# Final layer norm of a sandwich block: from a separate epilogue to a step inside the last layer's bodies

## The chip, the cores and the metric

The kernel runs on one core of a Trainium2 chip. The metric is the device time of one execution in microseconds (us), the median of three runs. The core has five engines that run their own instruction lists and meet at semaphores: TensorE (PE: matmuls and their weight loads), VectorE (DVE), ScalarE (ACT), GpSimd (POOL) and SyncE (SP), which only issues DMAs here.

## The reference

The input is 16 sequences of 256 tokens with 128 features, all float32. Two blocks follow each other, each with a layer norm (no gain, no bias) ahead of the block and one behind it:

```python
def _layernorm(x, axis=-1, eps=1e-05):
    m = jnp.mean(x, axis=axis, keepdims=True)
    v = jnp.var(x, axis=axis, keepdims=True)
    return (x - m) / jnp.sqrt(v + eps)

x = x + _layernorm(_L0_attn_ref(_layernorm(x, axis=-1), ...), axis=-1)   # full attention, 16 heads of 8
x = x + _layernorm(_L0_ffn_ref(_layernorm(x, axis=-1), ...), axis=-1)    # six layers, below
return x

# _L0_ffn_ref
for i in range(6):
    x = attn_layer(shift_tokens(x), ...) + x      # windowed attention, 16 heads of 64, windows of 32 tokens
    x = ffn_layer(shift_tokens(x), ...) + x       # norm with gain and bias, 128 -> 2 x 341, gelu gate, -> 128
```

The change is about the last `_layernorm` and the sum around it.

## The kernel before, in words

Two buffers in SBUF hold the state. `resid` holds x with 128 tokens on the partitions, 32 tiles of 128 features (two tiles per sequence). `stream` holds what goes through the six layers, turned: features on the partitions, 16 sequences of 256 tokens. So the final norm over features needs a transpose of `stream` back to tokens, which TensorE does by a matmul with the identity.

After the first block (some 400 us) the six layers run as one software pipeline. A body, `fused_step(spots)`, works on up to three pairs of sequences at once: `spots[0]` is a pair at its projections, `spots[1]` the pair before it at its attention, `spots[2]` the pair before that at its feed-forward part (`ff_...`). There are eight pairs (FF_STEPS = 8) in each layer. Every engine has its own `fused_step`, in which the order of its work is written out by hand; "even" and "odd" below are the two sequences of a pair. For j = 3 to 6 one body stands in a loop (`nc.Fori`) inside a loop over five layers; the bodies j=7 and those of the next layer's j=0, 1, 2 are written out within the layer loop. The last layer has a loop of its own for j = 3 to 6 and then three written-out bodies j=7, 8, 9, in which `spots[0]` (in 8 and 9) and `spots[1]` (in 9) are empty. The last step that touches a pair is VectorE's `ff_add` (L1844), which adds the feed-forward result to `stream`; it stands once in every body with a `spots[2]`.

Names that the steps below use, by engine:
- TensorE: `project` (L671), `project_v` (L684), `turn_unit` (L721), `scores` (L706), `mix` (L744, L746), `unify` (L764), `ff_turn_x` (L775), `ff_up_of` (L805; three blocks k = 0, 1, 2, each a gelu half and a linear half), `ff_down_of` (L819). Feed-forward transposes, the down projection and the output projection share one PSUM bank, `out_ps`.
- VectorE: `cosines` (L1720) and `sines` (L1736) read the projections, `row_maxima`, `lower` (L1751), `row_sums`, `turn_probs` (L1768), `add_output` (L1777), `ff_centre` (L1798, L1800), `ff_variance` (L1808, L1812), `ff_scale` (L1819), `ff_gate_of` (L1832), `ff_add` (L1844).
- ScalarE: copies out of PSUM, squares, exponentials, the gelu (L1165).
- GpSimd: `rotate` (L1395) and `scale_unit` (L1404), each over 128x1024 elements in SBUF, `newton` (L1381 to L1388, small), `normalise` (L1410), and `power` (L1328) for the reciprocal roots of the norms.
- SyncE: `spread_band` copies turned probabilities into `band`, 15 DMAs per sequence, in a loop over the 96 sequences of all layers; the stores to the output stand behind that loop.

After the first block `resid` is read again only at the end. There the epilogue runs in four parts of eight tiles (LN_PARTS = 4): TensorE turns all of `stream` by 32 transposes (L918), VectorE copies them out of PSUM (L1941) and centres each part (L1500 to L1502), ScalarE squares (L932), VectorE forms the variances (L1507, L1508), GpSimd the reciprocal roots, VectorE scales (L1951) and adds to `resid` (L1953), and SyncE stores each part, 512 KB, in one DMA (L374).

## Time and profile before

| what | value |
|---|---|
| median of 3 runs | 3528.06 us (3526.36 to 3529.74) |
| profiled execution, its own time | 3531.57 us |
| its span in the trace | 3529.7 us |
| granted TensorE clock, mean | 0.983 |

Times in the rows are microseconds from the start of the span. A line number such as L1844 is that of the kernel's file; where an instruction has `x4` it stands for four in a row merged into one line, with the duration of all of them. A bracket at the end of a row tells how long the engine was idle before it and who released it.

### The profile page before, as it was taken

What the parts mean: (1) busy time and instruction counts of PE and PEld (TensorE: products, weight loads), DVE (VectorE), ACT (ScalarE), POOL (GpSimd) and SP (SyncE); (2) the same over time, 40 slices, a digit from 0 to 9 for tenths busy, and PEclk for the clock granted to TensorE, in tenths of its full rate; (3) what the DMA queues carried; (4) which work ended last, traced back from release to release, by engine and by line L of the source; (5) the groups of instructions that cost most, each with busy time, mean ns of one, the idle gap of its engine ahead of it and who ended that gap; (6) DMA issues with size and microseconds to landing.
All of it is one profiled execution on the core that took longest, in us unless ns stands there. A gap on an engine that the chain in (4) does not pass through costs nothing.

```text
span 3529.7 us, 111650 instructions
## 1 busy us (share of the span) xinstructions
PE 3262.3 (92%) x42916; PEld 2098.7 (59%) x42916; DVE 2974.2 (84%) x3179; ACT 2088.4 (59%) x3321; POOL 2444.9 (69%) x2590
## 2 busy tenths in 40 slices
PE   5899589999999999999999999999999999999984
PEld 3555356666666665666665666666656666666653
DVE  5777579898898988888888888888888988889875
ACT  3666356666565665656666666665656656666652
POOL 0000378887887877877887878877878878788861
PEclk9999789999999999999999999999999999999997
DMA  2000011111211111111111111112111111111111
GB/s 67 2 0 0 1 32 27 34 33 36 51 40 35 33 33 52 34 42 35 33 32 46 45 39 34 31 26 55 46 34 32 28 48 48 41 32 26 33 36 35
DMA packets 92818, 120.93 MB, mean 34 GB/s; under 512 B 24896, under 2 KB 43072, under 8 KB 92480
## 3 DMA queue, kind: packets, MB, share of 16 engines
q1 hardware_dynamic: 81680, 102.45, 11.6%
q10 hardware_dynamic: 10800, 13.87, 1.4%
q8 instruction: 225, 3.69, 0.5%
q14 instruction: 113, 0.93, 0.1%
HBM read 19.75 MB, written 2.10 MB: 6 GB/s over the span
## 4 chain that ended last, share of the span: by engine, by line
PE 55%; DVE 16%; issue 10%; ACT 4%; POOL 1%; SPq 1%; DMA 1%; DVEq 0%; ACTq 0%; POOLq 0%
PE quad L671 16%; PE rest L764 8%; PE rest L706 6%; PE rest L721 6%; PE quad L684 4%; PE rest L744 4%; PE rest L819 4%; DVE area_d L1736 3%; PE quad L805 3%; DVE area_d L1720 3%; PE rest L746 3%; DVE sumsq L1711 2%; DVE row_max L1743 2%; ACT L1252 1%; PE rest L699 1%
## 5 line engine op out<-in xcount | busy, mean ns | idle before, releaser
L1395 POOL TENSOR_TENSOR area_d<-area_d 128x1024 f32<-128x1024 f32 x384 | 908.6, 2366 | 132.0 <-DVE area_d L1720 118.5
L1404 POOL TENSOR_TENSOR area_d<-area_d,rnorm 128x1024 f32<-128x1024 f32 x384 | 746.0, 1943 | 31.1
L671 PE MATMUL quad<-w_qkv_sb,shifted 128*128 128x512 f32 x1536 | 736.6, 602 | 19.1 <-ACT v_odd L1106 9.0
L721 PEld LDWEIGHTS rest<-ident_f,area_d 128*128 128x128 f32 x3072 | 361.0, 141 | 291.2 <-issue 215.2
L1070 ACT ACTIVATE squares<-quad 128x1024 f32<-128x1024 f32 x384 | 393.3, 1024 | 232.8 <-PE quad L671 232.8
L1720 DVE TENSOR_TENSOR area_d<-quad,table 128x1024 f32<-128x1024 f32 x384 | 467.3, 1217 | 50.9 <-ACT squares L1070 39.8
L1736 DVE TENSOR_TENSOR area_d<-quad,table 128x1024 f32<-128x1024 f32 x384 | 467.1, 1216 | 48.9 <-ACT squares L1070 46.4
L721 PE MATMUL rest<-ident_f,area_d 128*128 128x128 f32 x3072 | 478.9, 278 | 20.5 <-POOL area_d L1404 9.8
L1711 DVE TENSOR_REDUCE sumsq<-squares 128x16 f32<-128x1024 f32 x384 | 460.1, 1208 | 11.1 <-issue 11.1
L1099 ACT ACTIVATE area_c<-rest 128x512 f32<-128x512 f32 x384 | 226.8, 591 | 345.1 <-PE rest L721 344.8
L671 PEld LDWEIGHTS quad<-w_qkv_sb,shifted 128*128 128x128 f32 x1536 | 271.5, 192 | 245.8 <-issue 217.0
L1410 POOL TENSOR_TENSOR area_a<-area_a,row_inv 128x1024 f32<-128x1024 f32 x192 | 363.4, 1903 | 32.5 <-DVE row_inv L1760 28.7
L684 PE MATMUL quad<-w_qkv_sb,shifted 128*128 128x512 f32 x768 | 370.0, 604 | 9.6 <-DVE area_d L1736 9.6
L764 PE MATMUL rest<-area_b,w_o_sb 128*128 128x256 f32 x1536 | 348.3, 380 | 1.1 <-ACT area_b L1120 1.1
L706 PE MATMUL rest<-k_t,area_c 64*32 64x64 f32 x24576 | 298.9, 226 | 16.0 <-issue 16.0
L764 PEld LDWEIGHTS rest<-area_b,w_o_sb 128*128 128x128 f32 x1536 | 284.4, 190 | 36.9 <-ACT area_b L1120 1.4
L706 PEld LDWEIGHTS rest<-k_t,area_c 64*32 64x32 f32 x24576 | 264.0, 105 | 63.4 <-issue 62.0
L1113 ACT ACTIVATE area_a<-area_a 128x1024 f32<-128x1024 f32 x192 | 203.1, 1058 | 161.5 <-DVE area_a L1751 161.0
L1743 DVE TENSOR_REDUCE row_max<-rest 128x16 f32<-128x1024 f32 x192 | 234.4, 1221 | 73.4 <-PE rest L706 65.2
L805 PE MATMUL quad<-area_e,w_sb 128*128 128x512 f32 (+1 forms) x576 | 276.5, 604 | 19.3 <-DVE area_e L1832 17.4
L1120 ACT ACTIVATE area_b<-rest 128x1024 f32<-128x1024 f32 x192 | 197.1, 1027 | 132.3 <-PE rest L746 132.3
L1768 DVE STREAM_TRANSPOSE area_c<-area_a 128x1024 f32<-128x1024 f32 x192 | 230.3, 1218 | 49.6 <-POOL area_a L1410 49.6
(150 smaller groups left out, 5276.4 us busy)
## 6 DMA issues: line engine op xcount, KB each, us to landing
band<-area_c SPq DMA_DIRECT2D x1440, 64.0 KB
w_qkv_sb<-in_w_qkv ACTq DMA_DIRECT2D x15, 512.0 KB, 4.2
w_o_sb<-in_w_o ACTq DMA_DIRECT2D x5, 512.0 KB, 4.8
resid<-in_x SPq DMA_DIRECT2D x4, 512.0 KB, 5.9
result<-resid SPq DMA_DIRECT2D x4, 512.0 KB, 3.2
w_sb<-in_w ACTq DMA_DIRECT2D x5, 341.0 KB, 3.7
w_qkv_sb<-in_w_qkv SPq DMA_DIRECT2D x3, 512.0 KB, 6.5
w_sb<-in_w ACTq DMA_DIRECT2D x5, 192.0 KB, 2.5
```

Of the source, the lines that this page charges most:

```text
L671: last = mm(unit_ps[u % 2][:, i * CHUNK:(i + 1) * CHUNK], shifted[odd][:, tile * P:(tile + 1) * P], w_qkv_sb[:, at:at + CHUNK], start=True ...
L684: last = mm(unit_ps[tile][:, i * CHUNK:(i + 1) * CHUNK], shifted[odd][:, tile * P:(tile + 1) * P], w_qkv_sb[:, at:at + CHUNK], start=True, ...
L706: last = mm(score[w * WINDOW:(w + 1) * WINDOW, side * PAIRS + pair, :], q_t[rows, pair, at:at + WINDOW], k_t[rows, pair, at:at + 2 * WINDO ...
L721: last = mm(turn_ps[:, i * P:(i + 1) * P], rotated[:, u, at:at + P], ident_f[:, :], start=True, stop=True, is_transpose=True)
L764: product = mm(out_ps[:, 0:TOKENS], w_o_sb[:, pair, :], att_t[:, pair, :], start=pair == 0, stop=pair == PAIRS - 1)
L805: mm(unit_ps[k % 2][0:rows, i * CHUNK:(i + 1) * CHUNK], w1_sb[:, at:at + rows], ff_xn[:, :], start=True, stop=True).then_inc(ff_up, 1)
L1070: av(squares[:, u % 2, :], unit_ps[u % 2], ACT.Square).then_inc(squared, 1)
L1395: tt(rotated[:, u, :], rotated[:, u, :], by_sin[:, u % 2, :], ALU.add).then_inc(rotation_done, 1)
L1404: tt(unit, unit, rnorm[:, tile, side, :].unsqueeze(2).broadcast_to([P, HEADS, HEAD_DIM]), ALU.mult)\
L1711: red(sumsq[:, tile, side, :], by_head(squares[:, u % 2, :]), X, ALU.add).then_inc(summed, 1)
L1720: tt(by_head(rotated[:, u, :]), by_head(unit_ps[u % 2]), table[:, tile, 2 * side, :].unsqueeze(1).broadcast_to([P, HEADS, HEAD_DIM]), ALU. ...
L1736: tt(dst, src[:, :, ::-1, :], tab.unsqueeze(1).broadcast_to([P, HEADS, 2, HEAD_DIM // 2]), ALU.mult)\
```

## The change

The final norm moves into the last layer's bodies, one pair of sequences (four tiles, 256 KB of output) at a time. Body j of the last layer gets a number `final` = j - 3: the pair whose `ff_add` was in the body before. Within that body TensorE turns the pair into `out_ps` (four transposes), VectorE centres it into a new buffer, ScalarE squares it, VectorE forms the variance, GpSimd the reciprocal root, and VectorE adds the scaled rows to `resid` with four instructions. An additional body without any spots does the last pair. SyncE stores each pair; its stores still stand behind the loop of band copies. For this the last layer's loop for j = 3 to 6 is written out on all four engines, so that `final` is a constant in each body. The old epilogue goes.

```diff
@@ SyncE
-            for c in range(LN_PARTS):
-                sp.wait_ge(out_copied, c + 1)
-                rows = slice(c * LN_TILES, (c + 1) * LN_TILES)
+            for e in range(FF_STEPS):
+                sp.wait_ge(z_added, e + 2)
+                rows = slice(e * ff_chunks, (e + 1) * ff_chunks)
                 sp.dma_start(out.rearrange("(n p) d -> p n d", p=P)[:, rows, :], resid[:, rows, :])\
                   .then_inc(out_stored, 16)
@@ TensorE
+            def final_turn(e):
+
+                pe.wait_ge(ff_added, (DEPTH - 1) * FF_STEPS + e + 1 + FF_STEPS)
+                if not isinstance(e, int) or e < FF_STEPS - 1:
+                    pe.wait_ge(ff_xn_ready, (DEPTH - 1) * FF_STEPS + e + 2)
+                for i in range(ff_chunks):
+                    seq, tile = divmod(i, TILES)
+                    rows = stream[:, bass.ds(e * FF_SEQS + seq, 1), 1 + tile * P:1 + (tile + 1) * P]
+                    last = mm(out_ps[:, i * P:(i + 1) * P], rows.rearrange("p a n -> p (a n)"), ident_f[:, :],
+                              start=True, stop=True, is_transpose=True)
+                last.then_inc(z_turned, 1)
...
                 if spots[2]:
                     ff_up_of(*spots[2], 0)
+                if final is not None:
+                    final_turn(final)
                 if spots[0]:
                     turn_unit(*of(spots[0], 0), 1, 1)
...
                     turn_unit(*of(spots[0], 0), 3, 0)
+                if final is not None:
+                    pe.wait_ge(z_centred, final + 1)
                 if spots[1]:
                     unify(*of(spots[1], 0), spots[1][1], starts(spots[1]))
...
-            with nc.Fori(3, FF_STEPS - 1, engines=[pe.engine], hint_back_edge=True) as j:
-                fused_step(spots_of(j, 3, DEPTH - 1))
+            for j in range(3, FF_STEPS - 1):
+                fused_step(spots_of(j, 3, DEPTH - 1), j - 3)
             for j in range(FF_STEPS - 1, FF_STEPS + 2):
-                fused_step(spots_of(j, 3, DEPTH - 1, "last"))
+                fused_step(spots_of(j, 3, DEPTH - 1, "last"), j - 3)
+            fused_step((None,) * 3, FF_STEPS - 1)
@@ ScalarE: after take_out of the even sequence's second half, before the gelu of block 2
+            def final_square(e):
+                act.wait_ge(z_centred, e + 1)
+                act.wait_ge(z_ss_done, e + 1)
+                av(z_sq[:, :], z_xc[:, :], ACT.Square).then_inc(z_squared, 1)
@@ GpSimd: after scale_unit 3 of the even sequence, before rotate 0 of the odd one
+            def final_power(e):
+                pool.wait_ge(z_var_done, e + 1)
+                pool.wait_ge(z_added, e + 1)
+                power(z_rstd[:, :], z_var[:, :], ff_chunks).then_inc(z_rstd_done, 1)
@@ VectorE
+            def final_centre(e):
+
+                dve.wait_ge(z_turned, e + 1)
+                red(z_sum[:, :], ff_chunked(out_ps[:, :]), X, ALU.add).then_inc(z_summed, 1)
+                dve.wait_ge(z_summed, e + 1)
+                nc.vector.scalar_tensor_tensor(
+                    ff_chunked(z_xc), z_sum[:, :].unsqueeze(2).broadcast_to([P, ff_chunks, P]),
+                    -1.0 / DIM, ff_chunked(out_ps[:, :]), ALU.mult, ALU.add).then_inc(z_centred, 1)
+
+            def final_variance(e):
+
+                dve.wait_ge(z_squared, e + 1)
+                red(z_ss[:, :], ff_chunked(z_sq), X, ALU.add).then_inc(z_ss_done, 1)
+                dve.wait_ge(z_ss_done, e + 2)
+                ts(z_var[:, :], z_ss[:, :], 1.0 / DIM, EPS, ALU.mult, ALU.add).then_inc(z_var_done, 1)
+
+            def final_add(e):
+
+                dve.wait_ge(z_rstd_done, e + 1)
+                for i in range(ff_chunks):
+                    at = resid[:, bass.ds(e * ff_chunks + i, 1), :].rearrange("p a d -> p (a d)")
+                    last = nc.vector.scalar_tensor_tensor(at, z_xc[:, i * P:(i + 1) * P], z_rstd[:, i:i + 1], at, ALU.mult,
+                                                          ALU.add)
+                last.then_inc(z_added, 1)
...
                     row_sums(*of(spots[1], 1), 1)
+                if final is not None:
+                    final_centre(final)
                 if spots[2]:
                     ff_gate_of(*spots[2], 0)
...
                     ff_gate_of(*spots[2], 2)
+                if final is not None:
+                    final_variance(final)
                 if spots[0]:
                     row_maxima(*of(spots[0], 0), 0)
...
                     turn_probs(*of(spots[0], 0), 0)
+                if final is not None:
+                    final_add(final)
+                if spots[0]:
                     turn_probs(*of(spots[0], 0), 1)
```

## Rows read from the trace of the kernel before

**Rows 1.** The page, busy time and share of each engine

```profile
PE 3262.3 (92%) x42916; PEld 2098.7 (59%) x42916; DVE 2974.2 (84%) x3179; ACT 2088.4 (59%) x3321; POOL 2444.9 (69%) x2590
```

**Rows 2.** Timeline of L1844: start, duration, engine, line, operation

```profile
3037.46 0.75 DVE L1844 SCALAR_TENSOR_TENSOR stream<-rest,cols_down,stream 128x512 f32<-128x512 f32 x1 [0.22 <-PE rest L819]
3101.03 0.76 DVE L1844 SCALAR_TENSOR_TENSOR stream<-rest,cols_down,stream 128x512 f32<-128x512 f32 x1 [0.23 <-PE rest L819]
3162.79 0.75 DVE L1844 SCALAR_TENSOR_TENSOR stream<-rest,cols_down,stream 128x512 f32 x1 [0.36 <-PE rest L819]
...
3347.73 0.75 DVE L1844 SCALAR_TENSOR_TENSOR stream<-rest,cols_down,stream 128x512 f32 x1 [0.36 <-PE rest L819]
3415.20 0.75 DVE L1844 SCALAR_TENSOR_TENSOR stream<-rest,cols_down,stream 128x512 f32<-128x512 f32 x1 [0.21 <-PE rest L819]
...
3493.56 0.75 DVE L1844 SCALAR_TENSOR_TENSOR stream<-rest,cols_down,stream 128x512 f32<-128x512 f32 x1 [1.83 <-PE rest L819]
```

**Rows 3.** Waits from 3348.5 to 3415.5: total, times, longest

```profile
DVE area_e L1832 <- issue: 4.6, 1, 4.6
```

**Rows 4.** Timeline of VectorE in the epilogue

```profile
3495.06 1.29 DVE L1941 COPY area_c<-quad 128x512 f32<-128x512 f32 x2 [0.75 <-PE quad L918]
...
3524.50 1.23 DVE L1953 TENSOR_TENSOR resid<-resid,area_b 128x1024 f32<-128x1024 f32 x1
```

**Rows 5.** Timeline, small norm steps, in the first block and in body 9

```profile
100.42 0.61 DVE L1626 SCALAR_TENSOR_TENSOR resid<-area_c,seq_rstd,resid 128x128 f32<-128x128 f32 x2
...
3476.12 0.69 DVE L1798 TENSOR_REDUCE ff_sum<-rest 128x4 f32<-128x512 f32 x1 [2.05 <-PE rest L775]
...
3479.20 1.01 POOL L1328 TENSOR_TENSOR ff_rstd<-ff_var,neg_half 128x4 f32<-128x4 f32 x1 [31.87 <-DVE ff_var L1812]
```

**Rows 6.** Timeline of TensorE and VectorE in a looped body

```profile
3260.51 0.60 PE L721 MATMUL rest<-ident_f,area_d 128*128 128x128 f32 x4
...
3262.24 0.75 DVE L1832 SCALAR_TENSOR_TENSOR area_e<-quad,cols_lin,area_e 128x512 f32<-128x512 f32 x1 [1.71 <-ACT area_e L1165]
```

**Rows 7.** Busy time per stretch: PE, PEld, DVE, ACT, POOL, PEclk, DMA

```profile
3233.93:3260.53 26.60, 25.75 (x403) 17.86 (x403) 26.06 (x26) 17.14 (x31) 20.97 (x26) 1.00 0.12 30
3262.24:3275.36 13.12, 12.90 (x173) 8.07 (x172) 11.37 (x11) 8.58 (x11) 10.63 (x10) 1.00 0.31 75
```

**Rows 8.** Two lines over the whole run: ns least/median/most

```profile
L1819 DVE TENSOR_TENSOR area_e<-area_e,ff_rstd x48: 692/1809/1826, 541.8 to 3480.2; 128x512 f32<-128x512 f32 x48
...
L1404 POOL TENSOR_TENSOR area_d<-area_d,rnorm x384: 1901/1904/2235, 417.2 to 3428.4; 128x1024 f32<-128x1024 f32 x192
```

**Rows 9.** Timeline of GpSimd and VectorE around one `ff_scale`

```profile
3248.98 2.37 POOL L1395 TENSOR_TENSOR area_d<-area_d 128x1024 f32<-128x1024 f32 x1
...
3250.09 1.81 DVE L1819 TENSOR_TENSOR area_e<-area_e,ff_rstd 128x512 f32<-128x512 f32 x1
...
3251.43 2.23 POOL L1404 TENSOR_TENSOR area_d<-area_d,rnorm 128x1024 f32<-128x1024 f32 x1
```

**Rows 10.** Timeline where a table is made, VectorE and GpSimd

```profile
901.28 1.70 DVE L1785 TENSOR_TENSOR table<-rope_sb,scales_sb 128x256 f32<-128x256 f32 x2
...
902.26 0.44 POOL L1381 TENSOR_TENSOR newton_a<-bounded,guess 128x32 f32<-128x32 f32 x1
```

**Rows 11.** Timeline around `turn_probs` in a looped body

```profile
3231.90 2.36 POOL L1395 TENSOR_TENSOR area_d<-area_d 128x1024 f32<-128x1024 f32 x1
...
3232.07 1.25 DVE L1768 STREAM_TRANSPOSE area_c<-area_a 128x1024 f32<-128x1024 f32 x1 [1.00 <-POOL area_a L1410]
3233.93 1.22 DVE L1720 TENSOR_TENSOR area_d<-quad,table 128x1024 f32<-128x1024 f32 x1 [0.61 <-ACT squares L1070]
```

**Rows 12.** Timeline of TensorE, the even sequence's second `mix`

```profile
3254.42 0.50 PE L744 MATMUL rest<-band,area_b 128*64 128x160 f32 x4 [0.85 <-DVE area_a L1751]
```

**Rows 13.** Timeline of body 8, TensorE and VectorE

```profile
3444.29 5.42 PE L805 MATMUL quad<-area_e,w_sb 128*128 128x512 f32 x12
...
3446.98 2.36 DVE L1768 STREAM_TRANSPOSE area_c<-area_a 128x1024 f32<-128x1024 f32 x2
```

More of the change, by code:

```diff
@@ L821, in ff_down_of, with fused_step @@
                 product.then_inc(ff_down, 1)
-            def fused_step(spots):
+            def final_turn(e):
[8 more added lines that the diff above has]
+                last.then_inc(z_turned, 1)
+            def fused_step(spots, final=None):
                 if spots[0]:
@@ L1194, in renew_w2, with fused_step @@
                 load_w2(act, layer)
[L1196 removed]
+            def final_square(e):
+                act.wait_ge(z_centred, e + 1)
+                act.wait_ge(z_ss_done, e + 1)
+                av(z_sq[:, :], z_xc[:, :], ACT.Square).then_inc(z_squared, 1)
+            def fused_step(spots, final=None):
                 if spots[0]:
@@ L1262, in fused_step @@
                     take_out(*of(spots[1], 0), 1)
+                if final is not None:
+                    final_square(final)
                 if spots[2]:
@@ L1308, in _ @@
                     fused_step(spots_of(j, 3, layer, "start"))
-            with nc.Fori(3, FF_STEPS - 1, engines=[act.engine], hint_back_edge=True) as j:
-                fused_step(spots_of(j, 3, DEPTH - 1))
+            for j in range(3, FF_STEPS - 1):
+                fused_step(spots_of(j, 3, DEPTH - 1), j - 3)
             for j in range(FF_STEPS - 1, FF_STEPS + 2):
-                fused_step(spots_of(j, 3, DEPTH - 1, "last"))
-            for c in range(LN_PARTS):
-                ln_square(1, c)
+                fused_step(spots_of(j, 3, DEPTH - 1, "last"), j - 3)
+            fused_step((None,) * 3, FF_STEPS - 1)
         @block.gpsimd
@@ L1446, in fused_step @@
                     scale_unit(*of(spots[0], 0), 3)
+                if final is not None:
+                    final_power(final)
+                if spots[0]:
                     rotate(*of(spots[0], 1), 0)
@@ L1472, in _ @@
                     fused_step(spots_of(j, 3, layer, "start"))
-            with nc.Fori(3, FF_STEPS - 1, engines=[pool.engine], hint_back_edge=True) as j:
-                fused_step(spots_of(j, 3, DEPTH - 1))
+            for j in range(3, FF_STEPS - 1):
+                fused_step(spots_of(j, 3, DEPTH - 1), j - 3)
             for j in range(FF_STEPS - 1, FF_STEPS + 2):
-                fused_step(spots_of(j, 3, DEPTH - 1, "last"))
-            ln_power(1)
+                fused_step(spots_of(j, 3, DEPTH - 1, "last"), j - 3)
+            fused_step((None,) * 3, FF_STEPS - 1)
         @block.vector
@@ L1846, in ff_add, with fused_step @@
                     at, ALU.add, ALU.add).then_inc(ff_added, 1)
-            def fused_step(spots):
+            def final_centre(e):
[17 more added lines that the diff above has]
+                last.then_inc(z_added, 1)
+            def fused_step(spots, final=None):
                 if spots[0] and starts(spots[0]):
@@ L1893, in fused_step @@
                     ff_gate_of(*spots[2], 2)
+                if final is not None:
+                    final_variance(final)
                 if spots[0]:
@@ L1919, in fused_step @@
                     turn_probs(*of(spots[0], 0), 0)
+                if final is not None:
+                    final_add(final)
+                if spots[0]:
                     turn_probs(*of(spots[0], 0), 1)
@@ L1931, in _ @@
                     fused_step(spots_of(j, 3, layer, "start"))
[L1932 to L1933 removed]
+            for j in range(3, FF_STEPS - 1):
+                fused_step(spots_of(j, 3, DEPTH - 1), j - 3)
             for j in range(FF_STEPS - 1, FF_STEPS + 2):
[L1935 to L1953 removed]
+                fused_step(spots_of(j, 3, DEPTH - 1, "last"), j - 3)
+            fused_step((None,) * 3, FF_STEPS - 1)
 def rope_tables(np):
```

42 lines of the change are left out of this document (10 added, 32 removed).

## The prediction, made before the changed kernel was timed

> **What bounds the kernel now.** I read the page first: TensorE is busy 92% of the span and VectorE 84% [rows 1], so on an average over the kernel TensorE sets the pace. The change touches only the last layer and what follows it, so I then read the timeline of one instruction that stands once in every body, VectorE's `ff_add` [rows 2]. The reader is to see four things in its starts. Bodies run from the loop take (3347.73 - 3162.79) / 3 = 61.65 us. The first body after the layer loop, which is new code to the engines, takes 61.76. The written-out body j=2 before it takes 63.57, and the written-out body j=7, behind the exit from the last layer's loop, takes 67.47. The last `ff_add` ends at 3494.31, so 35.4 us of the 3529.7 us span are the final norm and the stores. The waits of j=7 say where its extra time lies: VectorE stood 4.6 us ahead of a gate with "issue" as the reason, that is, nothing that the profile shows was missing but the instruction [rows 3]. In the norm VectorE works nearly without a pause, from its first copy at 3495.06 to 3525.73, and the last 3.97 us are the last store [rows 4].
>
> **Removed: the tail.** The whole 35.4 us go. In their place comes the chain of the last pair alone. From the last `ff_add` to four transposes landed: 0.75 us [rows 4]. `final_add` of the pair before stands in VectorE's queue at that point and takes 1.15 us (four instructions, two of which cost 0.61 together and each further one 0.26 to 0.27 [rows 5]), so the centring starts 1.2 us after `ff_add`. From there the same steps in `ff_centre`, `ff_square`, `ff_variance` and `ff_power` run at the same sizes, and they took 3480.21 - 3476.12 = 4.1 us with nothing in their way [rows 5]. Then 1.15 us for the adds and a store: 3.97 us before for 512 KB, of which half the bytes are left; between 3.2 and 4.0, I take 3.8. Sum 1.2 + 4.1 + 1.15 + 3.8 = 10.3. Gain 25.1 us. The stores of the six pairs before it can't start earlier than SyncE's loop of band copies ends, because they stand behind it in its queue; all but the last two are then issued during the last two bodies, where nothing waits for them. So storing by pair is worth only the smaller last store.
>
> **Removed: the exit from the loop.** With j=3 to 7 in one line, the body j=7 should lose most of the 5.8 us by which it exceeds a looped body. Between 0 and 5.8; I take 5.0, since the first body of new code behind the layer loop took 61.76, 0.1 more than a looped one [rows 2]. Below: the written-out j=2 has 1.9 us over a looped body, so fresh code may cost something in each.
> By the Trainium skill (Runtime: NRT & Kernel Launch, Instruction fetch mechanics) the engines fetch straight code ahead and a taken branch breaks this; by that rule the gain is the full 5.8, and the trace agrees as far as j=7 and the 61.76 go, but the 63.57 speaks against it.
>
> **Added in the middle of a body.** TensorE's four transposes after `ff_up_of` 0 stand where such a group of four starts at 3260.51 now; it takes 0.60 us until its last one lands [rows 6], and since the end of the last overlaps the matmuls behind it, I take 0.45 as its cost to TensorE. VectorE's centring (twice 0.69) comes ahead of gate 0. There VectorE idles for 1.71 us until the gelu lets it start at 3262.24 [rows 6]; transposes landed at about 3261.1 put the gate at 3262.6, 0.4 later, which is what TensorE itself is late by. `final_variance` is a reduction of 0.69 and a statistic under 0.2, which may wait for a GpSimd instruction in flight, by up to its 2.37 us. From the gate to the addition of the output projection, 13.12 us, VectorE is busy for 11.37, ScalarE for 8.58 and GpSimd for 10.63 [rows 7]: the idle 1.75 takes in most of what VectorE gets, the 4.5 of ScalarE its square, and the 2.5 of GpSimd its power of 1.01 [rows 5]. That is the cover; without it the 0.9 and the wait would be paid in full. Three waits are added, and each has its cover: behind GpSimd's wait for the variance stands `rotate` of the odd sequence, which can't start before 3272.6 anyway (its `sines` and `cosines` end at about that time); behind ScalarE's wait for the centring, which ends near 3262.6, stands only the gelu of block 2, for which TensorE works until 3264; TensorE's own wait stands ahead of `unify`, eight us behind the centring. Cost of all this 0.45 us per body, from 0.4 to 1.5, in five bodies 2.2.
>
> **Added at the end of a body.** `final_add` is four small instructions with both tensors in SBUF. `ff_scale` is also of this kind: 0.69 at the least and 1.81 as its median; GpSimd's `scale_unit` takes 1.90 and at the most 2.23 [rows 8]. The timeline shows why: `ff_scale` is recorded from 3250.09 to 3251.90 while GpSimd's `rotate` ran to 3251.35, and the `scale_unit` behind it is one of those of 2.23 [rows 9]. Each waits for the other to finish. In the only place with two such VectorE instructions in a row, GpSimd's instruction started at 902.26 and was over at 902.70, ahead of the end of the pair at 902.98 [rows 10]: it got in between. Now the place: `final_add` comes between the two `turn_probs`, at 3231.07. `normalise` runs until 3231.9, so instruction 1 ends at 3232.2. `rotate`, 2.36 us long, is queued at 3231.90 [rows 11] and would get in next, so instruction 2 ends at 3234.8; 3 and 4 share with the short Newton steps and end at 3235.4. The second transpose of probabilities then starts at 3235.4 and not at 3232.07, and the next body's first product at 3236.55 and not at 3233.93, a lag of 2.6 us. If the four run together after `normalise`, they end at 3233.1 and the lag is 0.3.
> What is late next: from 3233.93 on VectorE is busy for 26.06 of 26.60 us [rows 7], and at 3254.42, within this stretch, the matmuls of `mix` have waited 0.85 us for its `lower` [rows 12]. So the lag goes to TensorE in full. It falls on bodies 4 to 7: 4 x 2.6 = 10.4, bounds 4 x 0.3 and 4 x 6.6 (a whole GpSimd instruction between every two). I take 2.6, nearest to the queue that the rows show at that place.
> The Trainium skill (SBUF — State Buffer, SBUF: two separate sides) calls the shared port pair an exclusive lock for a whole instruction; by it a whole GpSimd instruction may pass between every two adds, which is the third rival below with 3530 us, and the trace agrees for the one wait of `ff_scale`.
>
> **The last two bodies.** In j=8 no projection of a new pair covers GpSimd any more, so that the four short holds by `final_add` of j=7 may cost 4 x 0.25 = 1.0; between 0 and 1.0, I take 1.0. Later the centring stands ahead of gate 0 and of `turn_probs`, which feeds the band copies that `mix` waits for. The first four of twelve up matmuls (5.42 us from 3444.29) are through at about 3446.0, the transposes land at 3446.6, the centring ends at 3448.1, the gate at 3448.8, and `turn_probs` started at 3446.98 before [rows 13]: 1.8. In j=9 the same centring lies ahead of gate 0 but no transpose follows: between 0.4 and 1.8, taken as 1.1. Together 3.9.
>
> **Sum.** -25.1 - 5.0 + 2.2 + 10.4 + 3.9 = -13.6 us. The profiled execution took 3531.57 us with a span of 3529.7, which is 3.5 above the median of the three runs, 3528.06. I set the difference against the median: 3514.5, said as 3514.
>
> **The rivals.**
> First, VectorE keeps its turn and the four adds go in one piece: -13.6 - 9.2 = -22.8, 3505 us. For it: the pair of [rows 10] loses less than 0.1 us, so its order isn't certain. Against it: GpSimd's later start behind `ff_scale` shows that it takes its turn at once. Chance 0.22.
> Second, every written-out body stalls for its code as j=2 does, 1.9 us in each of five: the 5.0 is lost (-8.6), j=7 loses 3.9 of its 5.8 and the four new ones pay 7.6, so -8.6 - 3.9 + 7.6 = -4.9, 3523 us. Chance 0.12.
> Third, GpSimd gets a long instruction in between every two adds: 16 more, +2.4, 3530 us, no change that can be told. Against it: the Newton steps behind `rotate` are short. Chance 0.06.
> The other side: loading code costs each of the four newly written-out bodies what j=7 pays now, 5.8, and j=7 keeps its own. Then -8.6 + 23.2 = +14.6, 3543 us. It is slower from 2.2 us per new body on, and measurably from 3.9. VectorE's 4.6 speaks for it, the 61.76 of the first new body against it. Chance 0.06.
> My forecast has 0.50, with its own range 3508 to 3520; 0.04 is left for mixtures.
>
> **How the numbers follow.** The range 3503 to 3524 takes in the forecast, the first rival and the second, and leaves about 0.15 outside. A measurement of this kernel tells a change from none from about 0.2% on, 7 us, so faster means below 3521: 0.50 + 0.22, most of the mixtures and the faster edge of the second rival, 0.80. Within 0.2%: the rest of the second and the third, 0.14. Slower 0.06.
>
> **What would show it.** In the profile after: the last `ff_add` to the end of the span 10 us; j=7 without a wait of several us on "issue"; consecutive `ff_add` of bodies 4 to 7 about 64.7 us apart and not 61.65 (62.4 if the adds go in one piece); the four `final_add` instructions spread over 4 us, with GpSimd's `rotate` between the first and second; and `mix` waiting for `lower` by 2 us or more. The prediction is wrong if waits on "issue" appear in every new body, or if the distance between the adds is near 62.

## The result and the profile after

The changed kernel takes **3505.6 us** (median of four runs, 3503.9 to 3508.8) beside 3528.9 us for the kernel before (3526.4 to 3530.8) on the same chip. The ratio is 0.9935, with an interval of 0.9918 to 0.9953: 23 us, 0.65% faster. The prediction was 3514 us, range 3503 to 3524. The profiled execution took 3506.4 us with a span of 3504.5, which is 25.2 less than the span before. The decomposition below is of these two spans.

In the page after, VectorE's busy share has risen by a point against [rows 1]:

```profile
PE 3265.3 (93%) x42916; PEld 2103.3 (60%) x42916; DVE 2984.9 (85%) x3207; ACT 2089.3 (60%) x3327; POOL 2443.3 (70%) x2594
```

The timeline of `ff_add` (L1871 now) in the last layer, which answers to [rows 2]:

```profile
3098.48 0.75 DVE L1871 SCALAR_TENSOR_TENSOR stream<-rest,cols_down,stream 128x512 f32<-128x512 f32 x1 [0.23 <-PE rest L824]
...
3287.27 0.75 DVE L1871 SCALAR_TENSOR_TENSOR stream<-rest,cols_down,stream 128x512 f32<-128x512 f32 x1 [0.22 <-PE rest L824]
3350.14 0.75 DVE L1871 SCALAR_TENSOR_TENSOR stream<-rest,cols_down,stream 128x512 f32<-128x512 f32 x1 [0.22 <-PE rest L824]
```

The distances between such starts, for the two kernels and for those of the experiments (us; a body is named by its j; the first row is the start of the `ff_add` ahead of body 3):

| | before | after | after, 2nd execution | loop written out only | norm, loop kept | add moved | two instructions | all loops written out |
|---|---|---|---|---|---|---|---|---|
| start | 3101.03 | 3098.48 | 3098.67 | 3101.55 | 3097.28 | 3102.95 | 3100.80 | 3073.67 |
| 3 | 61.76 | 62.54 | 62.55 | 61.96 | 62.00 | 62.94 | 61.77 | 62.44 |
| 4 | 61.62 | 63.37 | 63.29 | 62.63 | 63.02 | 62.67 | 61.66 | 62.01 |
| 5 | 61.69 | 62.88 | 62.76 | 61.86 | 62.99 | 62.17 | 61.67 | 62.12 |
| 6 | 61.63 | 62.87 | 62.86 | 63.06 | 63.02 | 62.38 | 61.69 | 63.13 |
| 7 | 67.47 | 63.73 | 64.03 | 61.85 | 64.58 | 62.82 | 64.84 | 62.48 |
| 8 | 51.46 | 52.87 | 53.24 | 52.01 | 57.65 | 54.77 | 53.08 | 55.62 |
| 9 | 26.90 | 27.68 | 27.67 | 26.31 | 27.54 | 27.67 | 26.92 | 27.69 |

So the 25.2 us are: 26.1 won behind the last `ff_add`, 3.4 lost in the seven bodies (3.7 won in j=7, 7.1 lost in the others), and 2.5 won ahead of the last layer, in bodies whose work the change doesn't touch. Experiment 5 shows that this last part is no larger than the difference between kernels with the same code there.

**The tail.** The timeline of all engines from the last `ff_add` to the end:

```profile
3494.42 0.75 DVE L1871 SCALAR_TENSOR_TENSOR stream<-rest,cols_down,stream 128x512 f32<-128x512 f32 x1 [1.03 <-PE rest L824]
3495.09 1.13 DVE L1896 SCALAR_TENSOR_TENSOR resid<-z_xc,z_rstd,resid 128x128 f32<-128x128 f32 x4
...
3496.14 0.69 DVE L1878 TENSOR_REDUCE z_sum<-rest 128x4 f32<-128x512 f32 x1
...
3499.21 1.01 POOL L1345 TENSOR_TENSOR z_rstd<-z_var,neg_half 128x4 f32<-128x4 f32 x1 [4.74 <-DVE z_var L1889]
3500.26 1.14 DVE L1896 SCALAR_TENSOR_TENSOR resid<-z_xc,z_rstd,resid 128x128 f32<-128x128 f32 x4 [1.12 <-POOL z_rstd L1345]
```

From 3495.17, the end of the last `ff_add`, it is 0.97 us to the centring, 4.12 to the last adds, 1.14 for these, and 3.10 from their end at 3501.40 to the end of the span: 9.33, where 10.3 was predicted and 35.4 stood before. The start of the centring is set by the four adds of the pair before (1.13, from 3495.09); the transposes had landed by 3495.89, within them. Without GpSimd beside them four adds take 1.14.

**The adds in a body.** VectorE around `final_add` in body 6:

```profile
3292.74 1.19 DVE L1795 STREAM_TRANSPOSE area_c<-area_a 128x1024 f32<-128x1024 f32 x1
3293.86 4.04 DVE L1896 SCALAR_TENSOR_TENSOR resid<-z_xc,z_rstd,resid 128x128 f32<-128x128 f32 x4
3297.82 1.23 DVE L1795 STREAM_TRANSPOSE area_c<-area_a 128x1024 f32<-128x1024 f32 x1
3298.99 1.18 DVE L1747 TENSOR_TENSOR area_d<-quad,table 128x1024 f32<-128x1024 f32 x1
```

and GpSimd in the same stretch:

```profile
3292.91 1.90 POOL L1427 TENSOR_TENSOR area_a<-area_a,row_inv 128x1024 f32<-128x1024 f32 x1 [0.38 <-DVE row_inv L1787]
3294.76 2.40 POOL L1412 TENSOR_TENSOR area_d<-area_d 128x1024 f32<-128x1024 f32 x1
```

That is the picture that the prediction drew: 4.04 us and not 1.14, with `normalise` ending and the whole `rotate` within them. `cosines` starts 11.72 us after `ff_add`, and before it was 9.52 (3233.93 in [rows 11], with its `ff_add` at 3224.41): a lag of 2.2 us. But the body is only 1.2 us longer. The two halves of a body (body 5 before, body 6 after), cut at the even sequence's second `mix`; busy time of PE, PEld, DVE, ACT, POOL, then PEclk and DMA. Before:

```profile
3224.41:3254.42 30.01, 29.16 (x416) 19.62 (x414) 27.89 (x28) 19.34 (x34) 26.17 (x28) 1.00 0.13 33
3254.42:3286.04 31.62, 31.40 (x405) 19.48 (x406) 27.32 (x28) 19.26 (x30) 23.86 (x27) 1.00 0.13 31
```

and after:

```profile
3287.27:3318.36 31.09, 29.84 (x417) 19.76 (x415) 30.78 (x32) 18.90 (x33) 26.46 (x28) 1.00 0.14 34
3318.36:3350.14 31.78, 31.77 (x408) 19.85 (x409) 30.30 (x33) 20.16 (x31) 24.68 (x28) 1.00 0.13 33
```

The first half, where the lag runs, costs 1.08 us. The second, where transposes, centring and variance stand, costs 0.10: its window of before ends 0.06 ahead of that body's `ff_add`, which starts at 3286.10. What became of the other 1.1 of the lag: VectorE's variance statistic, before:

```profile
3247.05 0.87 DVE L1812 TENSOR_SCALAR ff_var<-ff_ss 128x4 f32<-128x4 f32 x1
```

and after:

```profile
3311.68 0.17 DVE L1839 TENSOR_SCALAR ff_var<-ff_ss 128x4 f32<-128x4 f32 x1
```

Before, it ended at 3247.92, just behind GpSimd's `scale_unit` (3245.99 to 3247.89), for which it had waited. After, that `scale_unit` (3309.76 to 3311.66) is 0.9 us late, counted from `ff_add`, but VectorE comes to the statistic 1.8 late, when it is over, and the 0.70 are saved. VectorE is then 1.1 late, and so is `lower` behind it, for which the second `mix` waits. The other 0.4 had gone before, in small pauses of VectorE. The waits of TensorE in this half:

```profile
3307.71 0.66 PE L726 MATMUL rest<-ident_f,area_d 128*128 128x128 f32 x4 [0.69 <-POOL area_d L1421]
3308.75 0.50 PE L749 MATMUL rest<-band,area_b 128*64 128x160 f32 x4 [0.38 <-DVE area_a L1778]
...
3318.36 0.50 PE L749 MATMUL rest<-band,area_b 128*64 128x160 f32 x4 [0.19 <-DVE area_a L1778]
```

Before there was one, 0.85 [rows 12]. Now there are three, 1.26 together, and none of 2 us. At the first of the two `mix` TensorE is 1.8 late, counted from `ff_add` (3308.75 and 3287.27, against 3244.11 and 3224.41); by the second it has won back 0.7, since it waits 0.19 there and not 0.85. The waits make up 0.4 of the 1.08 us; the other 0.7 stands in the busy time of its matmuls (29.84 for 29.16).

**The exit and the code.** Waits of TensorE at `scores` with "issue" as the reason, from the `ff_add` ahead of body 3 to the last one (total, times, longest):

```profile
PE rest L711 <- issue: 2.4, 3, 0.9
```

VectorE's 4.6 of [rows 3] is gone. The three waits of TensorE, at `scores`, lie in the bodies 3, 4 and 7, as at 3125.22:

```profile
3125.22 0.31 PE L711 MATMUL rest<-k_t,area_c 64*32 64x64 f32 x7 [0.79 <-issue]
```

These are the bodies that are longer than those beside them. Body 7 is 0.86 longer than 6, body 4 is 0.5 longer than 5.

"issue" says only that the profile shows nothing that the engine waited for, and it isn't always code. The longest such wait of TensorE in this stretch, at a `mix` in body 8 (6.72 us, and 6.12 before), ends 9.9 to 10.0 us behind the end of the second `turn_probs` in all twelve profiles, so there it is the band copies that it waits for. For the waits at `scores` that code is what was missing is argued, from experiments in which only loops or the place of code changed.

### The profile page after: what moved, and what is told of

Same layout as the page of the kernel before. It is cut to its first block, busy times and chain, and to the rows that moved or that the text cites. A ratio compares the mean times of both kernels' runs of the same rounds, so it can differ in the third digit from the quotient of the medians.

```text
span 3504.5 us, 111168 instructions
## 1 busy us (share of the span) xinstructions
PE 3265.3 (93%) x42916; PEld 2103.3 (60%) x42916; DVE 2984.9 (85%) x3207; ACT 2089.3 (60%) x3327; POOL 2443.3 (70%) x2594
## 4 chain that ended last, share of the span: by engine, by line
PE 54%; DVE 16%; issue 10%; ACT 3%; POOL 3%; SPq 1%; DMA 1%; DVEq 0%; ACTq 0%; POOLq 0%
PE quad L676 15%; PE rest L769 8%; PE rest L726 6%; PE rest L711 6%; PE quad L689 4%; PE rest L749 4%; PE rest L824 3%; DVE area_d L1763 3%; PE quad L810 3%; DVE area_d L1747 3%; DVE sumsq L1738 3%; PE rest L751 3%; DVE row_max L1770 2%; PE rest L704 1%; ACT L1268 1%
```

## The experiments

Each comparison is with the kernel before, run on the same chip. The first four ran together (before: 3533.5 us).

**1. Only the loop of the last layer written out.** The kernel before with, on all four engines,

```diff
-            with nc.Fori(3, FF_STEPS - 1, engines=[pe.engine], hint_back_edge=True) as j:
+            for j in range(3, FF_STEPS - 1):
```

> The kernel before with nothing changed but the last layer's loop for j = 3 to 6 written out on the four engines; the final norm stays in the epilogue. Theory A, the exit from the loop cost body 7 its extra time: body 7 falls from 67.5 us to 62 or 63, bodies 3 to 6 stay at 61.7 to 62.5, the time falls by 3 to 5 us to 3524 to 3526. Theory B, straight code costs loading time in every body: bodies 4 to 6 rise by over 1 us each and the time does not fall.

Measured: 3529.8 us, ratio 0.9992 (0.9982 to 1.0002), so the totals show no difference. In the profile body 7 falls to 61.85, so the whole 5.6 us of the exit are won, but the bodies 4 and 6 take 1.0 and 1.4 more and 3 and 5 0.2. TensorE waits at `scores` four times:

```profile
PE rest L706 <- issue: 3.8, 4, 1.6
```

Net 2.8 us in the five bodies. Neither theory fits alone: body 7 fell as the first said, while bodies 4 and 6 left its 61.7 to 62.5. VectorE's wait of 4.6 us is gone without the loop, but TensorE pays half of it back in straight code.

**2. The norm, with the loop kept.** The changed kernel with the loop back. The transposes of pairs 0 to 3 all read the first pair, so the sums written for those pairs are not the right ones; the number and size of the instructions are the same.

```diff
-            for j in range(3, FF_STEPS - 1):
+            with nc.Fori(3, FF_STEPS - 1, engines=[pe.engine], hint_back_edge=True) as j:
-                    rows = stream[:, bass.ds(e * FF_SEQS + seq, 1), 1 + tile * P:1 + (tile + 1) * P]
+                    at = e * FF_SEQS + seq if isinstance(e, int) else seq
+                    rows = stream[:, at:at + 1, 1 + tile * P:1 + (tile + 1) * P]
```

> The changed kernel with the last layer's loop for j = 3 to 6 kept. [...] Theory A: body 7 is 3 to 5 us longer than the 63.7 us of the changed kernel, bodies 4 to 6 stay near 62.9, the time is 3508 to 3511. Theory B (writing out gives nothing, all comes from the tail): the time is within 1 us of the changed kernel, 3505 to 3506.

Measured: 3511.1 us, ratio 0.9935 (0.9918 to 0.9952). That is the ratio of the changed kernel itself, so the totals show no gain from writing the loop out. Nor do the bodies: 3 to 7 are 315.6 us in sum here and 315.4 in the changed kernel, where body 7 is 0.85 shorter and bodies 3 and 4 are 0.9 longer. Without the norm (experiment 1) the same step was worth 2.8. Bodies 4 to 6 stand evenly at 63.0, which gives the norm's price in a body without waits on code as some 1.35 us, lag included. And body 7, still behind a loop exit, takes 64.58: only 1.6 more than the bodies ahead of it, where the exit cost 5.8 before. (Its body 8 ran at a mean granted clock of 0.85, against 0.94 in the changed kernel, and took 57.65. What moved the clock isn't shown.)

**3. The adds moved.** The changed kernel, with `final_add` to where GpSimd stands idle, waiting for the odd sequence's `cosines` and `sines`:

```diff
                     sines(*of(spots[0], 1), 0)
+                if spots[0] and final is not None:
+                    final_add(final)
+                if spots[0]:
                     cosines(*of(spots[0], 1), 0)
...
-                if final is not None:
-                    final_add(final)
                 if spots[0]:
                     turn_probs(*of(spots[0], 0), 1)
+                elif final is not None:
+                    final_add(final)
```

> The changed kernel with final_add moved, in bodies with a new pair, from between the two turn_probs to between sines and cosines of the odd sequence's unit 0, where GpSimd waits for cosines and holds nothing. Theory A, the lag comes from GpSimd's rotate getting in between the adds: the four adds take 1.1 to 1.4 us and not 4.05, bodies 4 to 7 fall from 62.9 to about 61.9 to 62.1, and the time falls by 3 to 4 us to 3502. Theory B, VectorE's added work of 4 us per body is what costs, wherever it stands: bodies stay near 62.9, no change.

Measured: 3506.0 us, ratio 0.9919 (0.9902 to 0.9935). The four adds now take 1.13 in every body, since GpSimd stands idle beside them:

```profile
3338.87 1.13 DVE L1896 SCALAR_TENSOR_TENSOR resid<-z_xc,z_rstd,resid 128x128 f32<-128x128 f32 x4
```

Bodies 4 to 7 are 62.67, 62.17, 62.38 and 62.82, 2.8 us less in sum than in the changed kernel. Where the adds lie decides whether they cost 1.13 or 4.04. I had expected bodies of 61.9 to 62.1; they are above that by up to 0.7, in body 7 beside a wait of TensorE at `scores` of 1.1 us. The ratios of the two kernels overlap, so that these 2.8 us are shown in the bodies and not in the total.

**4. Two instructions ahead of the loops.** The kernel before with two increments of unused semaphores among those with which VectorE begins:

```diff
             dve.sem_inc(ff_added, FF_STEPS)
+            dve.sem_inc(z_a, 1)
+            dve.sem_inc(z_b, 1)
             dve.sem_inc(ff_gated, GATED)
```

> The kernel before with two semaphore increments more at the start of VectorE's list, which moves the rest of its code by two instructions; no other work. Theory A, the 2.5 us that the changed kernel gained ahead of the last layer come from where VectorE's code lies against the blocks in which it is loaded: the bodies j=0 of layers 1 to 5 fall from 64.1 to 61.8 us and some of the j=1 bodies rise, the sum ahead of the last layer differs from before by 1 to 5 us. Theory B, they are a variation between runs: bodies j=0 stay at 64.1.

Measured: 3528.7 us, ratio 0.9983 (0.9974 to 0.9993). This is a change of no work at all, and it moves single bodies by more than 2 us. The total is lower by no more than 0.26%. The first body of a layer (j=0) takes 64.07 on average of five layers before and 61.75 here. VectorE's longest wait on issue from 880 to 940, before:

```profile
DVE sumsq L1711 <- issue: 2.3, 1, 2.3
```

and its only one here, in another place and smaller:

```profile
DVE stream L1847 <- issue: 1.4, 1, 1.4
```

In return j=1 takes 63.47 and not 62.11. The changed kernel has the same 61.75 at j=0, and so have all profiles with these loops but those of the kernel before and of experiment 1 (64.07). So a body changes with the place of VectorE's code.

In the last layer body 7 falls from 67.47 to 64.84, with its loop untouched, and VectorE's wait of 4.6 us is not there. So nearly half of the 5.8 that I booked as the price of the exit goes with no change of the exit. Whether the place of the code does that is open: there is one profile of each of the two kernels, and body 7 of the looped layers differs by up to 1.9 us between two executions of the same code (experiment 5).

**5. The changed kernel again.** No edit.

> The changed kernel once more, to have its time and its bodies beside the others on one chip. Both theories: a ratio of 0.993 to the kernel before and bodies 4 to 6 near 62.9 us. If the lengths of the bodies ahead of the last layer differ from those of its first profile, part of the first difference of 2.5 us there varies between executions.

Measured: 3505.1 us beside 3529.3, ratio 0.9928 (0.9909 to 0.9947). The bodies of the last layer agree with the first execution within 0.13 us in 3, 4, 5 and 6, 0.3 in 7 and 0.4 in 8. There the picture is one of the code and not of one execution. Ahead of the last layer this holds for j=0 (61.74 to 61.78 in both) and within 0.2 for 4 to 6, but not for the rest: in the first looped layer body 7 took 63.88 and then 65.82, and the next body 1 62.84 and then 64.64. The way from the first `ff_add` to that ahead of the last layer's body 3 shows what this comes to. It is 2523.0 us in the kernel before and in experiment 1, 2520.5 in experiment 4 and in the changed kernel, 2520.0 here, and from 2517.4 (experiment 7) to 2524.6 (experiment 3) over the six profiles that share the changed kernel's code in this part. So the 2.5 us won there can't be put down to the change.

**6 and 7. One add and two adds.** The changed kernel, whose `final_add` does only the first one (6) or two (7) of the four tiles for the pairs 0 to 4:

```diff
-                for i in range(ff_chunks):
+                for i in range(1 if e < 5 else ff_chunks):
```

> The changed kernel with only the first of the four instructions of final_add for pairs 0 to 4 (it leaves out the sum of three of their four tiles). Theory A, GpSimd's rotate gets in between the first and the second: the one instruction still waits for normalise, about 1.2 us, but the second turn_probs starts no more than 0.5 us late and bodies 4 to 7 take 61.7 to 62.0 us. Theory B, the wait ahead of the first add is what costs: bodies stay at 62.9.

> The changed kernel with the first two of the four instructions of final_add for pairs 0 to 4 (it leaves out the sum of two of their four tiles). Theory A: the second waits for the whole rotate, the two take 3.4 to 3.6 us, and bodies 4 to 7 are already at 62.4 to 62.8 us, most of the way to the 62.9 with four. Theory B, each instruction costs its own 0.3 us: bodies at about 62.2.

Measured, one run each: 3502.8 and 3500.9 us, spans 3500.9 and 3499.1. Bodies 4 to 7 take 62.54, 62.05, 61.96 and 61.98 with one add, and 62.35, 62.16, 62.28 and 63.15 with two. VectorE and GpSimd with one:

```profile
3291.62 1.90 POOL L1427 TENSOR_TENSOR area_a<-area_a,row_inv 128x1024 f32<-128x1024 f32 x1 [0.37 <-DVE row_inv L1787]
3292.57 1.10 DVE L1896 SCALAR_TENSOR_TENSOR resid<-z_xc,z_rstd,resid 128x128 f32<-128x128 f32 x1
3293.49 2.41 POOL L1412 TENSOR_TENSOR area_d<-area_d 128x1024 f32<-128x1024 f32 x1
```

and with two:

```profile
3289.78 3.47 DVE L1896 SCALAR_TENSOR_TENSOR resid<-z_xc,z_rstd,resid 128x128 f32<-128x128 f32 x2
...
3290.69 2.40 POOL L1412 TENSOR_TENSOR area_d<-area_d 128x1024 f32<-128x1024 f32 x1
```

The single add ends as `normalise` does (3293.67 and 3293.52); the second of two ends as `rotate` does (3293.25 and 3293.09). The second add alone so brings 2.4 us of the 4.04, the third and fourth only 0.3 each. With one add `cosines` comes as early as before, waiting 0.61 us for ScalarE as in [rows 11]; the body is 0.3 longer than a looped one and 0.1 to 0.2 longer than a straight one without the norm (61.86 and 61.84 in experiment 1), which is the price of the norm without a lag. With two the lag at `cosines` is 1.6, yet bodies 5 and 6 are only 0.1 and 0.3 longer than with one; with four it is 2.2, and they are 0.8 and 0.9 longer. So some 1.3 to 1.5 us of lag are absorbed, and what goes beyond is paid. The variance statistic shows by what. With one add it takes 1.02 us and ends with GpSimd's `scale_unit` (at 3309.66 and 3309.63):

```profile
3307.73 1.90 POOL L1421 TENSOR_TENSOR area_d<-area_d,rnorm 128x1024 f32<-128x1024 f32 x1
3307.93 0.67 DVE L1835 TENSOR_REDUCE ff_ss<-area_e 128x4 f32<-128x512 f32 x1
3308.64 1.02 DVE L1839 TENSOR_SCALAR ff_var<-ff_ss 128x4 f32<-128x4 f32 x1
```

With two adds it takes 0.17, as with four:

```profile
3307.02 0.17 DVE L1839 TENSOR_SCALAR ff_var<-ff_ss 128x4 f32<-128x4 f32 x1
```

My expectation for two adds had the mechanism (3.47 us, as its first theory said) and missed the bodies: 62.2 and 62.3 are what its second theory gave, and the first gave 62.4 to 62.8. It took a lag at `cosines` for a lag of the body.

**8. All loops written out, adds moved.** The kernel of experiment 3, with the loops over bodies and over layers written out on the four engines, and in body 8 the centring behind `turn_probs`:

```diff
-            with nc.Fori(0, DEPTH - 1, engines=[pe.engine], hint_back_edge=True) as layer:
-                with nc.Fori(3, FF_STEPS - 1, engines=[pe.engine], hint_back_edge=True) as j:
+            for layer in range(DEPTH - 1):
+                for j in range(3, FF_STEPS - 1):
```

> The kernel of e3 (adds between sines and cosines) with every loop over bodies and over layers written out on the four engines, and in body 8 the centring behind turn_probs instead of ahead of gate 0. Theory A, leaving and repeating a loop cost loading time and straight code costs little: the bodies 7, 0, 1, 2 and the first of each layer, which take 64 to 66 us in part, fall to 61.8 to 63; of 13 us per layer boundary over looped bodies at least 5 go, the time falls by 25 us or more to about 3480. Theory B, that time is the weight loads and tables of a new layer: they stay at 64 to 66 and the time falls by under 5 us.

Measured: **3479.1 us** (3477.0 to 3481.1), ratio 0.9856 (0.9839 to 0.9872). This is the fastest version, 50 us under the kernel before and 26 under the changed one. Straight code has waits of its own. From 1050 to 3080, in four layers:

```profile
PE rest L711 <- issue: 11.6, 15, 1.5
```

ScalarE too waits 2.0 us once in each layer (7.8 in all), ahead of a copy in body 2.

**9 and 10. Only the inner loops, and the order in body 8.** Experiment 3 with the inner loops of the five layers written out and the loop over layers kept (9); the same with the centring of body 8 behind `turn_probs` (10):

```diff
-                if final is not None:
+                early = spots[0] or not spots[1]
+                if final is not None and early:
                     final_centre(final)
...
                     turn_probs(*of(spots[1], 1), 1)
+                if final is not None and not early:
+                    final_centre(final)
```

> The kernel with the add moved (3506.0) with one more edit: the loop over bodies 3 to 6 inside the loop over layers is written out too, on all four engines; the loop over layers stays. The kernel with every loop written out was 27 us faster than the one with the add moved; this one tells whose those 27 us are. Theory one, the exits from the inner loop and its back edges pay: body 7 of each of the five layers falls from 64 to 65 us to about 62.3, 2 us each, and bodies 1 and 2 behind them stay; total 3492 to 3497. Rival, the taken branch that matters is the one back to the head of the layer loop: then the first body of a layer keeps its 65 to 66.7 and body 7 its 64 to 65, and the time stays at 3504 to 3507.

> The kernel before this one with one more edit: in body 8 of the last layer, the centring of the final norm stands behind the two turns of probabilities instead of ahead of them. The last two bodies were priced in the prediction at 1.8 us for j=8, because the band copies wait for these turns. If that mechanism is right, the length of body 8 falls by 1 to 1.8 us against the kernel beside it at the same granted clock in it, and nothing else moves. Rival: at body 8 TensorE's granted clock sets its length, and the order changes less than 0.5 us. Total by the one 1 to 2 us less than the kernel beside it, by the other the same.

Measured: 3493.8 and 3493.7 us, ratios 0.9882 (0.9864 to 0.9900) and 0.9883 (0.9867 to 0.9900). By ratios to the kernel before the steps are 0.9919 with loops, 0.9882 with the inner ones out, 0.9856 with none: 13 and 9 us. The intervals of the last two overlap, so that the 9 rest on the bodies: 1.9 us less per layer. The mean length of a body over the five looped layers:

| j | 3 | 4 | 5 | 6 | 7 | 0 | 1 | 2 | sum |
|---|---|---|---|---|---|---|---|---|---|
| before | 64.94 | 61.73 | 61.73 | 61.74 | 64.70 | 64.07 | 62.11 | 63.57 | 504.6 |
| adds moved (3) | 65.22 | 61.74 | 61.77 | 61.73 | 65.91 | 61.76 | 62.96 | 63.82 | 504.9 |
| inner loops out (9) | 62.37 | 63.08 | 61.99 | 63.23 | 63.34 | 62.24 | 62.65 | 62.23 | 501.1 |
| all out (8) | 62.32 | 62.20 | 62.00 | 62.17 | 62.33 | 62.64 | 63.02 | 62.54 | 499.2 |

Experiment 9's total came out as its first theory said, but not by the exits alone: body 3 lost 2.9, body 7 2.6 and body 2 1.6, while 4 and 6 got 1.3 and 1.5 longer. The rival, by which body 3 keeps its 65, is out. The mean of body 3 hides two kinds. In the kernel before it took 61.99 in the first looped layer and 61.76 in the last layer, which has a loop of its own, and 65.3 to 66.7 in the other four, where the branch back to the head of the layer loop lies ahead of it and ScalarE waits 2.4 to 2.7 us at `shifted`. So entering an inner loop cost nothing; it cost only behind that branch. And the branch alone didn't either, since experiment 9 keeps it and has 62.2 to 62.7 there. What straight code costs shows in TensorE's waits on issue. Four layers with loops (experiment 3), from 1050 to 3080, the three largest groups (weight loads left out here, as they overlap):

```profile
PE rest L711 <- issue: 10.7, 9, 1.8
ACT shifted L1068 <- issue: 10.5, 6, 2.7
DVE stream L1871 <- issue: 6.2, 4, 1.7
```

and the two largest with the inner ones written out (experiment 9):

```profile
PE rest L711 <- issue: 18.5, 20, 1.7
PE quad L676 <- issue: 5.3, 4, 1.5
```

The waits of ScalarE and VectorE are gone, and TensorE's come more often. The order in body 8 made no difference that the totals can show. Its own length can't tell, since TensorE's granted clock in it was 0.91 in one profile (54.85 us) and 0.88 in the other (56.02). But the stretch within it for which the order matters can: from the first up matmul to the `mix` that waits for the band copies. That `mix` is, for the kernel before, the changed one, experiment 9 and experiment 10,

```profile
3459.28 0.81 PE L744 MATMUL rest<-band,v_odd 128*64 128x160 f32 x4 [6.12 <-issue]
3459.79 0.81 PE L749 MATMUL rest<-band,v_odd 128*64 128x160 f32 x4 [6.72 <-issue]
3446.15 0.81 PE L749 MATMUL rest<-band,v_odd 128*64 128x160 f32 x4 [6.74 <-issue]
3450.19 0.81 PE L749 MATMUL rest<-band,v_odd 128*64 128x160 f32 x4 [4.84 <-issue]
```

and the first up matmuls start at 3444.29, 3443.08, 3429.26 and 3435.22. So the stretch takes 15.0 us without the norm, 16.7 and 16.9 with the centring ahead of `turn_probs`, and 15.0 with the centring behind it. That is 1.9 us, won where the first theory of experiment 10 looked for its 1 to 1.8. In the length of the body it is hidden, as the part ahead of the up matmuls was 2.4 us longer in experiment 10, at a granted clock of 0.90 and not 0.95.

## Why the prediction came out as it did

Faster was right, and the range held the time. The sum was -13.6 us, and 25.2 were won between the profiled executions. Half of the 11.6 us between the two is the lag by `final_add`. Term by term, for the spans (the halves of body 6 before and after differ by 1.13 and 0.11 us; what is left of bodies 3 to 7 is booked under the exit):

| step | predicted | measured |
|---|---|---|
| tail | -25.1 | -26.1 |
| exit from the loop, with what the new straight code costs | -5.0 | -3.8 |
| in the middle of five bodies | +2.2 | +0.5 |
| lag by `final_add`, four bodies | +10.4 | +4.5 |
| last two bodies | +3.9 | +2.2 |
| ahead of the last layer | 0 | -2.5 |

**Tail: right**, 9.33 for 10.3. The adds of the pair before set the start of the centring, as predicted, at 0.97 for 1.2, and the end of the last store took 3.1 and not 3.8.

**Exit: the place right, the cause only in part, and the size partly luck.** Body 7 lost 3.74 though it got 1.24 of norm, so 5.0 are gone, as I took. But the bodies 3 and 4 pay 1.1 together beside `scores` that wait on issue, and writing the loop out isn't what won most of it: with the norm in and the loop kept (experiment 2) bodies 3 to 7 take only 0.2 us more. The second rival (every new body stalls by 1.9) is out as it stood; two of the four stall, by 0.5 to 0.6 each. The other side (5.8 per body) is out. By experiments 2 and 4 the 5.8 isn't the price of an exit as such: it was 1.6 and 3.2 behind the same exit with other code around it. Why it was as high as 5.8 in the kernel before stays open. Writing out all loops gave some 22 us (by the ratios 0.9919 and 0.9856), and TensorE waits on issue in straight code too, 15 times at `scores` in four layers without any loop, up to 1.5 us at a time. By the Trainium skill (Runtime: NRT & Kernel Launch, Instruction fetch mechanics) a taken branch breaks the fetching ahead and straight code streams. The 22 us agree with it in sign; the waits in straight code don't agree with its second half, if code is what they wait for.

**Middle of a body: right in kind, 0.1 and not 0.45.** The up matmuls in a body before:

```profile
3258.79 1.88 PE L805 MATMUL quad<-area_e,w_sb 128*128 128x512 f32 x4
3260.94 1.88 PE L805 MATMUL quad<-area_e,w_sb 128*128 128x512 f32 x4
3263.05 1.95 PE L805 MATMUL quad<-area_e,w_sb 128*85 128x512 f32 x4 [0.22 <-DVE area_e L1832]
```

and after, with the transposes between the first and the second group:

```profile
3322.73 1.88 PE L810 MATMUL quad<-area_e,w_sb 128*128 128x512 f32 x4
3324.45 0.60 PE L836 MATMUL rest<-ident_f,stream 128*128 128x128 f32 x4
3325.32 3.84 PE L810 MATMUL quad<-area_e,w_sb 128*128 128x512 f32 x8
```

The second group starts 2.59 behind the first and not 2.15: the transposes cost TensorE 0.44 at that point, as predicted. But half of it comes back at once, since TensorE had waited 0.22 ahead of the third group and no longer does. I had left this wait out. The gate starts 0.24 later against the first group, and not 0.4. GpSimd's power fitted into its own wait, as predicted.

**Lag by `final_add`: the step that failed.** The mechanism held in its detail: `normalise`, then all of `rotate` between the first add and the second (experiments 6 and 7), 4.04 us. The lag behind it was 2.2 for 2.6. The step "so the lag goes to TensorE in full" failed. I read that VectorE was busy for 26.06 of 26.60 us [rows 7] as "it can't catch up". But a part of this busy time was waiting: the statistic of 128x4, recorded as 0.87 us, does 0.17 of work and waits 0.70 for GpSimd. Once VectorE is late, that wait is gone. With the small pauses it leaves 1.1 per body for TensorE, 4.5 in four bodies and not 10.4. So the `ff_add` are 62.9 apart and not 64.7, nearer to the 62.4 that I had given for the adds in one piece, and no `mix` in these bodies waits 2 us. The first rival (adds in one piece, 3505 us) gave the measured time and is nevertheless wrong as a mechanism at that place, so that its number was luck; experiment 3 is what it looks like, with bodies of 62.2 to 62.8. The third rival (a long instruction between every two adds) is out, 4.04 us. The Trainium skill (SBUF — State Buffer, SBUF: two separate sides) has the pair of ports locked for a whole instruction; the add of 1.10 us with `normalise` beside it and the 3.47 us of two adds agree.

**Last two bodies: 2.2 for 3.9.** In j=9 it was 0.8 for 1.1. In j=8 it was 1.4 for 2.8, and the profile divides it. The first up matmul starts only 0.1 later, counted from `ff_add`, where I had put 1.0 for the holds. From there to the `mix` that waits for the band copies it is 1.7 more, for the 1.8 of the centring ahead of `turn_probs`, and experiment 10 wins them back by the order. Behind that `mix` 0.4 is gained, which I hadn't counted: the granted clock was 0.71 there and not 0.66 (3459.79 to 3466.74, and 3459.28 to 3466.66 before).

**Ahead of the last layer: not foreseen, and not shown to be the change's.** A change of the end of the code moved bodies that it doesn't contain, j=0 by 2.3 us in each of five layers, as experiment 4 does with two instructions. In sum this is lost among the others: with the same code there experiment 3 came out 1.6 us above the kernel before and not below it.

## What to carry to other kernels

Before you book a delay of one engine as paid in full, look for instructions behind it whose recorded time is far above their work: this is waiting on another engine, and a late engine doesn't wait. Put small two-input VectorE work where GpSimd waits for VectorE, and not ahead of a long GpSimd instruction: the same four instructions cost 1.1 us or 4.0. If a kernel's bodies sit in loops, read the waits on issue around each loop before anything else; here writing out all loops was worth as much as the whole change, while one loop alone was worth 2.8 us or 0.2, by what stood around it.

## What the hardware showed that was not expected

- The position of code alone moves single bodies by more than 2 us. Two more instructions on VectorE moved its wait on issue from one place to another in each of five layers, with the means of two bodies changing by -2.3 and +1.4 us.
- Straight code has its own waits: TensorE at its groups of small matmuls (`scores`, 128 of 64x64 in a group), up to 1.7 us at a time. In experiments 1 and 9 they fall on bodies 4 and 6 more than on the others, with all loops written out (8) they don't. Why isn't settled.
- Entering an inner loop cost time only behind the branch back of the outer one: body 3, the first of the inner loop, took 65.3 to 66.7 us behind the branch back to the head of the layer loop, 61.8 and 62.0 without that branch ahead of it, and 62.2 to 62.7 with the branch but without the inner loop.
- Recorded time can be waiting: the same 128x4 statistic of VectorE stands at 0.87 us while GpSimd's `scale_unit` runs and at 0.17 when it is over.
